# Rolling the windows of a three-part kernel into hardware loops, and moving a row scaling from GpSimd to ScalarE

## The chip, the cores and the metric

The kernel runs on one core of one Trainium2 chip. The metric is device time in microseconds (us). The engines are TensorE (PE, its weight loads are PEld), VectorE (DVE), ScalarE (ACT), GpSimd (POOL) and the DMA queue's SyncE (SP). Each engine works through its own instruction stream and meets the others only by waiting on semaphores.

## The reference

The input is 16 sequences of 256 positions with 128 channels. Four blocks follow each other, each on a layer norm of x and added to x: `M`, a state-space scan (Mamba-like); `F`, two layers of windowed attention with a gated MLP; `P`, an attention with squared scores and a decay; and `F` again. The part of `P` that the change touches, cut down:

```python
S = jnp.einsum('bhtd,bhsd->bhts', Q, K)                 # 16 heads of 8 channels
Tm = 2 * jnp.log(jnp.abs(S) + 1e-7) + jnp.log(scale)
Z = Tm + log_G[..., :, None] - log_G[..., None, :]      # masked to s <= t
P = jnp.exp(Z - Z.max(-1))                              # = ((|S|+eps) * e / rowmax)^2
y = einsum(P, V) / P.sum(-1)
```

## The kernel before

Work is written by hand in windows. In each of the phases M, F (layers 0 and 1), P and F (layers 0 and 1), one window advances three sequences at once: each step of the work has a stage 0, 1 or 2 (`M_STAGES`, `F_STAGES`, `P_STAGES`), and a window does stage 0 of one sequence, stage 1 of the sequence before and stage 2 of the one before that. A window of one engine is a list of step names in a fixed order (`M_ORDER`, `F_ORDER`, `P_ORDER`); nothing reorders them later. Buffers alternate with the parity of the window.

Synchronisation: a `Stages` object gives each engine three semaphores per phase, one per stage. `done(step)` adds one when a step ends; `at(i, step)` gives the semaphore and the count at which step `step` of sequence `i` has ended. A step begins with a few `wait_ge(*stages.at(i, ...))` calls: mostly the producer of its input first, and then the older readers of the buffer that it overwrites.

`run_windows` (line 83, for M and P) and `run_layers` (line 149, for F) are Python loops over 18 and 34 windows (16 sequences, 2 x 16 with both layers, and two windows to fill and drain). They write every window out: `i` is a Python number, every wait is against a constant, and every address is fixed. The program so has 6290 DVE, 6622 ACT, 1624 POOL and 14506 PE instructions ahead of lowering.

In P each sequence has 8 groups (row half t = 0 or 1, head group g = 0 to 3) of 4 heads, with n = 128 columns for t = 0 and 256 for t = 1. A group passes: PE `bc` and `s` (decay and scores into PSUM), ACT `e` (Exp, four activations with a per-row bias, line 1048) and `ab` (Abs, line 1055), DVE `u` (their product into `p_s`, line 1123), DVE `m` (row maximum, line 1128), DVE `rm` (its reciprocal, line 1133), POOL `n` (`p_s` times `p_rm`, line 1168, one instruction for t = 0 and two for t = 1), ACT `p` (Square, one wide activation, line 1062), PE `pT` (transposes), DVE `pe` (copy out) and PE `o`.

In F, `kn` (line 825), `qa` (831), `qb` (899, POOL), `qs` (838), `T` (639, PE), `Te` (743, ACT) form the rotary part, `s`, `nm`, `p`, `rs`, `pn`, `pT`, `pe`, `o` the attention, and `vv`, `rv`, `hn`, `w1`, `g`, `u`, `w2` the MLP. In M, each of the eight steps g is DVE `bx` (line 503) and DVE `h` (the scan, line 510).

Of the kernel before, what the change touches and what calls it, by code (L numbers as in the profile page):

```python
# [13 lines left out]
P = 128  # L14
F32 = mybir.dt.float32
BF16 = mybir.dt.bfloat16
ALU = mybir.AluOpType
# [65 lines left out]
def run_windows(eng, stages, step, count):  # L83


    n = 1 + max(stages.stage.values())

    def window(k, parity, live):
        for s in stages.order:
            lag = stages.stage[s]  # L90
            if lag in live:
                step(s, k - lag, (parity - lag) % 2)

    for k in range(1, count + n):
        window(k, k % 2, [lag for lag in range(n) if 1 <= k - lag <= count])

# [27 lines left out]
P_ORDER = {  # L124
# [24 lines left out]
def run_layers(eng, stages, step, count):  # L149
# [12 lines left out]
    for k in range(1, 2 * count + n):  # L162
        window(k, k % 2, [lag for lag in range(n) if 1 <= k - lag <= 2 * count], lambda lag: int(k - lag > count))


def build(nc, ins, out):
    with ExitStack() as ctx:
# [847 lines left out]
        def p_act(act, s, i, b):  # L1015
# [41 lines left out]
            elif k == "p":  # L1057
                t, g = a
                n = P * (t + 1)
                act.wait_ge(*p_before(pe_p, i, "pT", t, g, 2))  # L1060
                act.wait_ge(*pool_p.at(i, f"n{t}{g}"))
                op = nc.scalar.activation(p_p[:, g % 2, :, 0:n], p_s[:, g % 2, :, 0:n], ACT.Square)
            op.then_inc(*act_p.done(s))

        def p_dve(dve, s, i, b, z_at):
# [63 lines left out]
            elif k == "rm":  # L1129
                t, g = a  # L1130
                dve.wait_ge(*p_before(pool_p, i, "n", t, g, 2))
                dve.wait_ge(*dve_p.at(i, f"m{t}{g}"))
                op = nc.vector.reciprocal(p_rm[:, g % 2], p_m[:, g % 2])  # L1133
# [23 lines left out]
        def p_pool(pool, s, i, b, x_at):  # L1157
            k, a = s.rstrip("0123456789"), [int(x) for x in s[len(s.rstrip("0123456789")):]]
            if s == "x":
                pool.wait_ge(*dve_p.at(i, "y1"))  # L1160
                op = nc.gpsimd.tensor_tensor(seq(X, x_at), seq(X, x_at), p_y[:].rearrange("p t h d -> p (t h d)"), ALU.add)
            elif k == "n":
                t, g = a
                n = P * (t + 1)
                pool.wait_ge(*dve_p.at(i, f"rm{t}{g}"))
                for j in range(0, 4, 4 // (t + 1)):
                    q = slice(j, j + 4 // (t + 1))
# [217 lines left out]
```

## Time and profile before

| | us |
|---|---|
| three runs | 3163.86, 3172.86, 3172.94 (median 3172.86) |
| the profiled execution's own time | 3163.86 |
| its span in the trace | 3162.1 |
| PE / DVE / ACT / POOL busy | 2688.1 / 2503.4 / 2183.9 / 1576.6 |
| PEld busy | 1820.9 |

The phases follow each other: M starts its first window at about 32 us, the first F its first at 616, P at 1589 and the second F at about 2200. Between them lie layer norms of a dozen us. TensorE's granted clock is at or near full for most of the span. Busy times are read against the span of one phase, since each phase has another limit.

### The profile page before, as it was taken

How to read it: one execution, taken by the hardware profiler on the slowest of the kernel's cores; microseconds unless marked ns; L12 is line 12 of the kernel's file. 1: busy time of each engine (PE TensorE's matmuls, PEld its weight loads, DVE VectorE, ACT ScalarE, POOL GpSimd, SP SyncE). 2: the span in 40 equal slices, each digit the busy share in tenths (PEclk: the TensorE clock that was granted, in tenths of full speed). 3: DMA queues.
4: the chain of work that ended last, by engine and by line, in shares of the span. 5: the costliest groups of instructions: out<-in, count | busy, mean ns of one | idle time of the engine just before them, and what ended most of it. 6: DMA issues, size and time to landing. Idle time of an engine off the chain costs nothing. (4 is left out here: it accounts for less than half of the span.)

```text
span 3162.1 us, 55481 instructions
## 1 busy us (share of the span) xinstructions
PE 2688.1 (85%) x18784; PEld 1820.9 (58%) x18784; DVE 2503.4 (79%) x3831; ACT 2183.9 (69%) x5603; POOL 1576.6 (50%) x1265
## 2 busy tenths in 40 slices
PE   4888888579999999999579999995799998999996
PEld 2444444256666666666457777774466666666664
DVE  6999999767777777777569998997677777777774
ACT  5788888357776677767458888884577676776764
POOL 4666666445555455545323444343455454555542
PEclk9999999789999999999889999998899999999998
DMA  3000000000000000000000000000000000000000
GB/s 88 1 1 1 1 1 1 0 1 1 1 1 1 12 12 1 1 1 1 23 1 1 1 1 2 2 2 1 1 1 1 1 2 12 12 2 1 1 1 27
DMA packets 17236, 17.74 MB, mean 6 GB/s; under 512 B 3997, under 2 KB 14942, under 8 KB 16862
## 3 DMA queue, kind: packets, MB, share of 16 engines
q1 hardware_dynamic: 16958, 14.19, 1.5%
q8 instruction: 155, 2.54, 0.3%
q14 instruction: 123, 1.01, 0.1%
HBM read 12.09 MB, written 2.10 MB: 4 GB/s over the span
## 5 line engine op out<-in xcount | busy, mean ns | idle before, releaser
L907 POOL TENSOR_TENSOR f_p<-f_p,f_rs 128x512 f32<-128x512 f32 (+1 forms) x256 | 321.2, 1255 | 732.3 <-DVE f_rs L856 732.3
L899 POOL TENSOR_TENSOR f_qb<-f_kn,f_tab 128x512 f32<-128x512 f32 x256 | 444.7, 1759 | 172.5 <-DVE f_kn L825 172.5
L752 ACT ACTIVATE f_p<-pair,f_nm 128x128 f32<-128x128 f32 (+1 forms) x1024 | 389.9, 393 | 192.4 <-DVE f_nm L845 191.7
L548 POOL TENSOR_TENSOR m_hc<-m_h,m_c 128x512 f32<-128x512 f32 x256 | 328.8, 1306 | 171.1 <-DVE m_h L510 169.9
L1168 POOL TENSOR_TENSOR p_s<-p_s,p_rm 128x512 f32<-128x512 f32 x192 | 223.4, 1178 | 353.7 <-DVE p_rm L1133 353.7
L510 DVE TENSOR_TENSOR_SCAN m_h<-m_a,pair 128x1024 f32<-128x1024 f32 x128 | 292.1, 2282 | 2.9
L706 PE MATMUL bank<-f_hnT,f_w 128*128 128x256 f32 (+1 forms) x768 | 214.2, 402 | 81.1 <-DVE f_u L882 77.9
L815 DVE TENSOR_REDUCE f_ss<-f_sq 128x16 f32<-128x1024 f32 x128 | 155.2, 1213 | 138.8 <-ACT f_sq L723 138.7
L624 PE MATMUL pair<-f_wqkv,f_hT 128*128 128x512 f32 x512 | 255.9, 623 | 10.2 <-DVE f_kn L825 8.3
L408 PE MATMUL bank<-m_hc,ident 128*128 128x512 f32 x512 | 258.6, 651 | 4.9 <-POOL m_hc L548 4.9
L667 PE MATMUL pair<-ident,f_p 128*128 128x128 f32 x1536 | 244.5, 282 | 17.1 <-POOL f_p L907 6.9
L831 DVE TENSOR_TENSOR f_qa<-f_kn,f_tab 128x1024 f32<-128x1024 f32 x128 | 240.5, 1879 | 0.2
L466 ACT ACTIVATE m_a<-m_delta,m_A 128x255 f32<-128x255 f32 x512 | 216.0, 495 | 25.5 <-DVE m_h L510 24.4
L681 PEld LDWEIGHTS pair<-f_pT,f_v 128*64 128x64 f32 x3072 | 149.7, 136 | 141.6 <-issue 139.0
L845 DVE TENSOR_REDUCE f_nm<-pair 128x4 f32<-128x512 f32 (+1 forms) x256 | 208.6, 815 | 12.2 <-PE pair L654 10.1
L838 DVE TENSOR_TENSOR f_qa<-f_qa,f_qb 128x1024 f32<-128x1024 f32 x128 | 185.0, 1445 | 41.2 <-POOL f_qb L899 41.2
L654 PE MATMUL pair<-f_kT,f_qT 64*128 64x128 f32 (+1 forms) x2048 | 211.5, 325 | 0.0
L752 ACT ACTIVATION_READ_ACCUMULATOR f_p<-pair,f_nm 128x1 f32 x1024 | 207.9, 203 | 0.0
L639 PE MATMUL bank<-ident,f_qa 128*128 128x128 f32 x1024 | 162.9, 282 | 48.4 <-DVE f_qa L838 40.7
L706 PEld LDWEIGHTS bank<-f_hnT,f_w 128*128 128x128 f32 (+1 forms) x768 | 123.6, 181 | 139.5 <-DVE f_u L882 106.6
L681 PE MATMUL pair<-f_pT,f_v 128*64 128x128 f32 (+1 forms) x3072 | 197.9, 264 | 5.8 <-DVE f_pT L850 4.0
L667 PEld LDWEIGHTS pair<-ident,f_p 128*128 128x128 f32 x1536 | 168.3, 142 | 57.0 <-POOL f_p L907 34.0
(182 smaller groups left out, 6524.1 us busy)
## 6 DMA issues: line engine op xcount, KB each, us to landing
f_wqkv<-in_f_wqkv SPq DMA_DIRECT2D x4, 768.0 KB, 4.0
X<-in_x SPq DMA_DIRECT2D x16, 128.0 KB, 2.6
out_x<-X SPq DMA_DIRECT2D x16, 128.0 KB, 2.0
f_w<-in_f_w SPq DMA_DIRECT2D x4, 341.0 KB, 3.5
f_wo<-in_f_wo SPq DMA_DIRECT2D x4, 256.0 KB, 2.7
sel<-in_sel SPq DMA_DIRECT2D x1, 768.0 KB
f_w<-in_f_w SPq DMA_DIRECT2D x4, 192.0 KB, 3.3
p_wqk<-in_p_wqk SPq DMA_DIRECT2D x1, 512.0 KB
```

Of the source, the lines that this page charges most:

```text
L408: mm = nc.tensor.matmul(bank[1][:], ident[:], m_hc[:, g % 4, n].rearrange("p c l -> p (c l)"), start=g == 0 and n == 0, stop=g == NG - 1 a ...
L510: op = nc.vector.tensor_tensor_scan(m_h[:, g % 2].rearrange(flat), m_a[:, g % 2].rearrange(flat), pair[2][:], 0.0, ALU.mult, ALU.add)
L548: op = nc.gpsimd.tensor_tensor(m_hc[:, g % 4, n], m_h[:, g % 2, n], m_c[:, g % 2, n].unsqueeze(1).broadcast_to([P, EC, L]), ALU.mult)
L624: mm = nc.tensor.matmul(half(pair[0], n), f_hT[:, t * P:t * P + P], fw["wqkv"][:, n * 512:n * 512 + 512], start=True, stop=True)
L667: mm = nc.tensor.transpose(PT_PS[:, j * P:j * P + P], f_p[:, t, j, y * P:y * P + P], ident[:])
L681: mm = nc.tensor.matmul(OT_F[DH * e:DH * e + DH, c, q0:q1], f_v[:, b, y, h, :], w, start=y == 1 or t == 0, stop=y == 0, skip_group_check=True)
L706: mm = nc.tensor.matmul(bank[1][0:HR[c], n * L:n * L + L], fw["w1"][:, x * HID + c * P:x * HID + c * P + HR[c]], f_hnT[:], start=True, sto ...
L752: op = nc.scalar.activation(f_p[:, t, j, k0:k1], SC[:, j, k0:k1], ACT.Exp, bias=f_nm[:, t, j:j + 1], accum_out=f_sm[:, t, j:j + 1])
L831: op = nc.vector.tensor_tensor(f_qa[:, t].rearrange("p (x h) d -> p x h d", x=2), f_kn[:, t].rearrange("p (x h) d -> p x h d", x=2), f_tab ...
L899: op = nc.gpsimd.tensor_tensor(f_qb[:, t, :, o].rearrange("p (x h) d -> p x h d", x=2), f_kn[:, t, :, 32 - 32 * e:64 - 32 * e].rearrange(" ...
L907: op = nc.gpsimd.tensor_tensor(f_p[:, t, :, k0:k1], f_p[:, t, :, k0:k1], f_rs[:, t, :].unsqueeze(2).broadcast_to([P, 4, k1 - k0]), ALU.mult)
L1168: op = nc.gpsimd.tensor_tensor(p_s[:, g % 2, q, 0:n], p_s[:, g % 2, q, 0:n], p_rm[:, g % 2, q].unsqueeze(2).broadcast_to([P, 4 // (t + 1), ...
```

## The change

Three edits.

1. `run_windows` and `run_layers` become loops of the engine (`eng.Fori`). The first two windows and the last two stay written out (between the two layers of F as well), and 14 windows of each stretch become 7 rounds of a loop whose body is two windows. There are six such loops on each engine: M, F layer 0, F layer 1, P, and F twice again; 42 rounds in all, that hold 84 of the 104 windows. Inside a loop `i` is a register value, so each count waited for and each address that depends on `i` is computed in a register.
2. In P the step `n` on POOL is gone. ACT `p` takes `p_rm` as its per-row scale, which it can do for one head at a time: four activations in place of one. DVE `rm` now waits for the ACT `p` two groups before, as the POOL `n` did not exist any more.
3. `P_STAGES` and `P_ORDER` are other tables: DVE, PE and ACT do the same steps (but for `n`) in another order and with other stages.

```diff
@@ run_windows
-    for k in range(1, count + n):
-        window(k, k % 2, [lag for lag in range(n) if 1 <= k - lag <= count])
+    odd = (count - n + 1) % 2
+    for k in range(1, n + odd):
+        window(k, k % 2, range(min(k, n)))
+    with eng.Fori(0, (count - n + 1) // 2) as p:
+        for b in range(2):
+            window(2 * p + (n + odd + b), (n + odd + b) % 2, range(n))
+    for k in range(count + 1, count + n):
+        window(k, k % 2, range(k - count, n))
@@ P_STAGES, P_ORDER (one line of each engine's table)
-    "pool": "n00 n01 n02 n03 n10 n11 n12 n13 x"}
+    "pool": "x"}
...
@@ run_layers
-    for k in range(1, 2 * count + n):
-        window(k, k % 2, [lag for lag in range(n) if 1 <= k - lag <= 2 * count], lambda lag: int(k - lag > count))
+    for k in (1, 2):
+        window(k, k % 2, range(k), lambda lag: 0)
+    for layer in range(2):
+        with eng.Fori(0, (count - 2) // 2) as p:
+            for b in (1, 0):
+                window(2 * p + (layer * count + 4 - b), b, range(n), lambda lag: layer)
+        if layer == 0:
+            for k in (count + 1, count + 2):
+                window(k, k % 2, range(n), lambda lag: int(k - lag > count))
+    for k in (2 * count + 1, 2 * count + 2):
+        window(k, k % 2, range(k - 2 * count, n), lambda lag: 1)
@@ p_act
+                act.wait_ge(*dve_p.at(i, f"rm{t}{g}"))
                 act.wait_ge(*p_before(pe_p, i, "pT", t, g, 2))
-                act.wait_ge(*pool_p.at(i, f"n{t}{g}"))
-                op = nc.scalar.activation(p_p[:, g % 2, :, 0:n], p_s[:, g % 2, :, 0:n], ACT.Square)
+                for j in range(4):
+                    op = nc.scalar.activation(p_p[:, g % 2, j, 0:n], p_s[:, g % 2, j, 0:n], ACT.Square,
+                                              scale=p_rm[:, g % 2, j:j + 1])
@@ p_dve
             elif k == "rm":
                 t, g = a
-                dve.wait_ge(*p_before(pool_p, i, "n", t, g, 2))
                 dve.wait_ge(*dve_p.at(i, f"m{t}{g}"))
+                dve.wait_ge(*p_before(act_p, i, "p", t, g, 2))
@@ p_pool
-            elif k == "n":
...
-                    op = nc.gpsimd.tensor_tensor(p_s[:, g % 2, q, 0:n], p_s[:, g % 2, q, 0:n],
-                                                 p_rm[:, g % 2, q].unsqueeze(2).broadcast_to([P, 4 // (t + 1), n]), ALU.mult)
```

What a loop's body looks like, at three places. First VectorE in M, two of the eight pairs of `bx` and scan of a window. The names in brackets are the semaphores that an instruction and the pure waits ahead of it wait for (`m_dve_1` is VectorE's own). Before:

```order
L503 TENSOR_TENSOR pair<-m_dx,pair 128x1024 [waits m_dve_1,m_pool_1,m_pe_1]
L510 SCALAR_TENSOR_TENSOR m_h<-m_a,pair 128x1024 [waits m_pool_2,m_act_2,m_dve_1]
L503 TENSOR_TENSOR pair<-m_dx,pair 128x1024 [waits m_dve_1,m_pool_1,m_pe_1]
L510 SCALAR_TENSOR_TENSOR m_h<-m_a,pair 128x1024 [waits m_pool_2,m_act_2,m_dve_2]
L489 TENSOR_TENSOR m_r<-bank,m_bc 32x256 [waits m_act_1]
```

and now, in the loop (REGISTER_ALU and ISA rows are register operations, and each can carry one wait):

```order
L513 REGISTER_ALU
L515 REGISTER_ALU [waits m_pool_1,m_pe_1]
L516 TENSOR_TENSOR pair<-m_dx,pair 128x1024 [waits m_dve_1]
L519 REGISTER_ALU
L520 REGISTER_ALU [waits m_dve_2]
L521 REGISTER_ALU [waits m_act_2]
L523 SCALAR_TENSOR_TENSOR m_h<-m_a,pair 128x1024 [waits m_pool_2]
```

The scan's wait for the `bx` just ahead of it (`m_dve_2` or `m_dve_1`) was the last of its three, on the scan itself; it is now the first, and two register operations stand between it and the scan.

Second, VectorE in F, the rotary steps `kn` and `qa` and the MLP's `u1`. Before:

```order
L825 TENSOR_TENSOR f_kn<-pair,f_rn 128x1024 [waits f_pool_0,f_act_0]
L845 TENSOR_REDUCE f_nm<-pair 128x4 [waits f_act_1,f_pe_1]
L831 TENSOR_TENSOR f_qa<-f_kn,f_tab 128x1024 [waits f_pe_0,f_table,f_dve_0]
L882 SCALAR_TENSOR_TENSOR f_u<-bank,f_b,f_g 85x256 [waits f_act_2]
L838 TENSOR_TENSOR f_qa<-f_qa,f_qb 128x1024 [waits f_pool_0,f_dve_0]
```

and now, in the loop:

```order
L836 REGISTER_ALU
L837 REGISTER_ALU [waits f_act_0]
L838 TENSOR_TENSOR f_kn<-pair,f_rn 128x1024 [waits f_pool_0]
L855 REGISTER_ALU
L858 TENSOR_REDUCE f_nm<-pair 128x4 [waits f_act_1,f_pe_1]
L841 REGISTER_ALU
L843 REGISTER_ALU [waits f_table,f_dve_0]
L844 TENSOR_TENSOR f_qa<-f_kn,f_tab 128x1024 [waits f_pe_0]
L892 REGISTER_ALU
L895 SCALAR_TENSOR_TENSOR f_u<-bank,f_b,f_g 85x256 [waits f_act_2]
```

The work stands in the same order. The wait for the fresh input (`f_act_0` for `kn`, which is ACT's `rn`) was on the instruction, behind the older one; it is now on a register operation ahead of it.

Third, ScalarE in P, around one `p` (L1062 before, L1076 now). Before:

```order
L1048 ACTIVATE p_e<-pair,p_hgT 128x256 [waits p_dve_1,p_dve_0,p_pe_1]
L1048 ACTIVATE p_e<-pair,p_hgT 128x256 x3
L1055 ACTIVATE p_a<-pair 128x1024 [waits p_dve_1,p_pe_1]
L1062 ACTIVATE p_p<-p_s 128x1024 [waits p_pool_1,p_pe_1]
L1048 ACTIVATE p_e<-pair,p_hgT 128x128 [waits p_dve_1,p_dve_0,p_pe_0]
```

and now, in the loop:

```order
L1056 REGISTER_ALU
L1061 ACTIVATE p_e<-pair,p_hgT 128x256 [waits p_dve_1,p_dve_0,p_pe_1]
L1061 ACTIVATE p_e<-pair,p_hgT 128x256 x3
L1073 REGISTER_ALU
L1074 REGISTER_ALU [waits p_dve_1]
L1076 ACTIVATE p_p<-p_s,p_rm 128x256 [waits p_pe_1]
L1076 ACTIVATE p_p<-p_s,p_rm 128x256 x3
```

One wide activation that waited for POOL is now four that wait for VectorE's `rm`.

## Rows read from the trace of the kernel before

**Rows 1.** The page: busy us, share of the span, instructions.
```profile
PE 2688.1 (85%) x18784; PEld 1820.9 (58%) x18784; DVE 2503.4 (79%) x3831; ACT 2183.9 (69%) x5603; POOL 1576.6 (50%) x1265
```

**Rows 2.** Busy time by stretch: M, P and the second F.
```profile
core 0: us, PE busy (x) PEld busy (x) DVE busy (x) ACT busy (x) POOL busy (x), PEclk, DMA share, GB/s
60.00:580.00 520.00, 437.00 (x1587) 232.97 (x1587) 503.99 (x395) 424.48 (x874) 355.79 (x304) 0.92 0.00 1
...
1640.00:2120.00 480.00, 444.04 (x4206) 358.73 (x4204) 433.73 (x719) 389.73 (x817) 198.70 (x176) 1.00 0.01 2
2320.00:3040.00 720.00, 661.26 (x4857) 450.76 (x4856) 554.38 (x910) 508.02 (x1487) 374.69 (x285) 1.00 0.01 4
```

**Rows 3.** One line's instructions: min/median/max ns, first and last start (M, P).
```profile
L480 DVE TENSOR_SCALAR m_xr<-Z,m_rr x32: 273/750/1282, 31.7 to 522.2; 128x128 f32<-128x128 f32 x32
...
L1070 DVE TENSOR_SCALAR p_zc<-Z x16: 283/284/293, 1588.7 to 2117.3; 128x256 f32<-128x256 f32 x16
```

**Rows 4.** The chain that ended last, second F: start us, us, what.
```profile
2671.35 3.48 POOL f_qb L899 x2
...
3092.53 3.48 POOL f_qb L899 x2
```

**Rows 5.** The same chain, inside one window of F.
```profile
2719.95 0.17 DVE f_mv L871 x2
2720.12 0.07 issue
2720.19 1.18 POOL f_ve L911
...
2740.03 1.03 ACT f_sq L723
```

**Rows 6.** VectorE in order of time, M: start us, us.
```profile
302.75 1.21 DVE L503 TENSOR_TENSOR pair<-m_dx,pair 128x1024 f32<-128x1024 f32 x1
304.00 2.29 DVE L510 TENSOR_TENSOR_SCAN m_h<-m_a,pair 128x1024 f32<-128x1024 f32 x1
306.41 1.23 DVE L503 TENSOR_TENSOR pair<-m_dx,pair 128x1024 f32<-128x1024 f32 x1
```

**Rows 7.** TensorE in order of time, F.
```profile
2711.83 0.89 PE L681 MATMUL pair<-f_pT,f_v 128*64 128x128 f32 x16
```

**Rows 8.** ScalarE's groups by form: busy us, mean ns, idle before.
```profile
L466 ACT ACTIVATE m_a<-m_delta,m_A 128x255 f32<-128x255 f32 x512 | 216.0, 495 | 25.5 <-DVE m_h L510 24.4
...
L1048 ACT ACTIVATE p_e<-pair,p_hgT 128x256 f32<-128x256 f32 x256 | 99.4, 468 | 12.3 <-PE pair L980 11.5 <-PE pair L996 0.5
```

**Rows 9.** ScalarE in order of time, P.
```profile
1922.88 1.57 ACT L1048 ACTIVATE p_e<-pair,p_hgT 128x256 f32<-128x256 f32 x4
...
1925.22 1.08 ACT L1062 ACTIVATE p_p<-p_s 128x1024 f32<-128x1024 f32 x1
1926.17 1.17 ACT L1048 ACTIVATE p_e<-pair,p_hgT 128x128 f32<-128x128 f32 x4
...
1935.88 0.63 ACT L1062 ACTIVATE p_p<-p_s 128x512 f32<-128x512 f32 x1
```

**Rows 10.** Groups by form in P: GpSimd's scaling and VectorE's product.
```profile
L1168 POOL TENSOR_TENSOR p_s<-p_s,p_rm 128x512 f32<-128x512 f32 x192 | 223.4, 1178 | 353.7 <-DVE p_rm L1133 353.7
...
L1123 DVE SCALAR_TENSOR_TENSOR p_s<-p_a,p_e 128x1024 f32<-128x1024 f32 x64 | 85.7, 1339 | 7.9 <-ACT p_p L1062 7.9
```

**Rows 11.** VectorE in order of time, P: the same product twice.
```profile
1920.52 1.71 DVE L1123 SCALAR_TENSOR_TENSOR p_s<-p_a,p_e 128x1024 f32<-128x1024 f32 x1
...
1926.78 1.21 DVE L1123 SCALAR_TENSOR_TENSOR p_s<-p_a,p_e 128x1024 f32<-128x1024 f32 x1
```

**Rows 12.** DMA: queues that fetch instructions (packets, MB, share), a small load's landing.
```profile
q8 instruction: 155, 2.54, 0.3%
q14 instruction: 123, 1.01, 0.1%
...
f_b<-in_f_b SPq DMA_DIRECT2D x4, 3.0 KB, 2.5
```

More of the change, by code:

```diff
@@ L1157, in p_pool @@
         def p_pool(pool, s, i, b, x_at):
[L1158 to L1161, printed above, removed]
-            elif k == "n":
[L1163 to L1167, printed above, removed]
-                    op = nc.gpsimd.tensor_tensor(p_s[:, g % 2, q, 0:n], p_s[:, g % 2, q, 0:n],
-                                                 p_rm[:, g % 2, q].unsqueeze(2).broadcast_to([P, 4 // (t + 1), n]), ALU.mult)
-            op.then_inc(*pool_p.done(s))
+            pool.wait_ge(*dve_p.at(i, "y1"))
+            nc.gpsimd.tensor_tensor(seq(X, x_at), seq(X, x_at), p_y[:].rearrange("p t h d -> p (t h d)"),
+                                    ALU.add).then_inc(*pool_p.done(s))
         block = ctx.enter_context(nc.Block())
```

27 rows, old and new, of tables (P_ORDER, P_STAGES) are left out of this document.

## The prediction

> **What bounds the kernel now.** I read the page's shares first [rows 1]. PE is busy 85% and DVE 79%, and neither is an answer, since M, F and P have different limits. So the second view is busy time by stretch [rows 2], beside the length of a window in each phase. In M a window takes (522.2 - 31.7) / 15 = 32.7 us, in P (2117.3 - 1588.7) / 15 = 35.2 us [rows 3]; in F the same two POOL instructions come back in the chain after (3092.53 - 2671.35) / 15 = 28.1 us [rows 4].
>
> In M, DVE is busy 504 of 520 us, 97%: the engine sets the pace. In F, PE is busy 661 of 720 us (92%, 25.8 us of a window), DVE 77%, ACT 71%, POOL 52%. In P, PE has 444 of 480 us (92.5%, 32.6 us of a window), DVE 90% (31.8 us), ACT 81% (28.6 us), POOL 41% [rows 2]. F and P are thus held by PE plus the hand-overs that it can't hide, about 2.3 us of a window in F and 2.6 in P. The chain of F shows what those hand-overs are: it goes from engine to engine, DVE to POOL to ACT to PE and back, and an instruction whose input has just come starts 0.07 us after its producer's end [rows 5]. A hand-over so costs almost nothing today, and this is what the change touches most.
>
> **Edit 1, the loops.** They remove work from no engine. 84 of 104 windows go into loops: 14 in M, 56 in F, 14 in P. What they add, in three parts.
>
> (a) Register operations between the fresh wait and the work. Today the wait for the fresh input sits on the instruction itself, and the older waits, long met, ahead of it. In the loop the fresh wait comes first, on a register operation, and one or two register operations stand behind it. Those ahead of the fresh wait are hidden, since the engine is waiting or still at work; those behind it lie bare in each hand-over. The trace has no register operation, so I bound it. Below: 16 matmuls with their 16 weight loads go out in 0.89 us [rows 7], which is 0.028 us for one instruction slot. Above: a `bx` that has to pass a pure wait starts 0.12 us after the end of the scan before it (304.00 + 2.29 to 306.41) [rows 6]. I take 0.06 us, near the 0.07 us of a whole hand-over.
>
> In M, each scan starts 0.04 us after its `bx` ends (302.75 + 1.21 to 304.00) [rows 6], as its wait for it is the last. In the loop two register operations stand between that wait and the scan; with DVE 97% busy nothing takes this up. Eight scans x 2 x 0.06 = 1.0 us a window, x 14 = +13 us (7 to 27 by the bounds).
>
> In F, I count about 16 hand-overs in one turn of the chain (`mv`-`vv`-`rv`-`pn`, `qb`-`qs`-`T`-`Te`, `u`-`w2`, `xT`-`hT`-`qk`-`sq`-`ss`-`cl`-`lr`-`rn`-`kn`), each with one operation bare behind its fresh wait: 16 x 0.06 = 1.0 us a window, x 56 = +54 us (25 to 107). PE, at 92%, does not have the sequencer's lead to absorb them, since each of its groups begins with a wait.
>
> In P, DVE and ACT are in the same position, with the new work of edit 2 on top; I count the same 1.0 us a window, +14 us (7 to 27).
>
> (b) The end of a round: one register add, the branch, and a block of some three register operations at the top, five slots of 0.06 = 0.3 us, on each engine at about the same time: 42 x 0.3 = +13 us (5 to 25). The Trainium skill ("Advanced Engine Details and Errata", Control Flow Timing) puts a compare-and-branch at about 108 ns, which alone would be an estimate of 4.5 us for the 42 rounds; no run here shows it yet, and the sum would not move by more than 2 us.
>
> (c) Instruction fetch. Unrolled, 2.54 + 1.01 MB come through two queues that are busy 0.3% and 0.1% of the time [rows 12], so fetching hides behind the work today and the loops have nothing to win here. What a jump back costs is not in this trace. Below it is nothing (the body is still there). Above: each jump waits for a transfer of its own, and a load of 3 KB lands after 2.5 us [rows 12]; 42 x 2.5 = 105 us. I leave it at nothing in the sum and keep it as a rival.
>
> **Edit 2, the scaling.** POOL loses 12 instructions of 1.18 us a sequence, 14 us of a window [rows 10]. It sat idle before them, waiting for `rm`, so POOL is not what gains; the path of a group from `u` to `pT` gets shorter by 1.2 to 2.4 us. ACT pays. A group with t = 1 was one activation of 1.08 us; four with a per-row operand over 256 columns take 1.57 us by the nearest row, `e` [rows 9]: +0.49. For t = 0, 1.17 against 0.63: +0.54 [rows 9]. With four groups of each, +4.1 us. `e` reads PSUM and uses a bias; the activation that reads SBUF with a per-row scale has 495 ns against 468 [rows 8], so 16 x 0.027 = 0.4 us more: +4.5 us. ACT goes from 28.6 to 33.1 us of a window, above PE's 32.6 and DVE's 31.8.
>
> DVE is relieved a little: its `u` takes 1.71 us while POOL runs and 1.21 us otherwise, 1.34 in the mean [rows 10, 11], so 4 x 0.13 = 0.5 us a window. It was not the bound.
>
> **Edit 3, the new order.** It can at best place the work so that the busiest engine never waits: 33.1 us. Today's order leaves 2.6 us above the busiest engine. With the same 2.6 us I get 35.7 us; since two engines are now within 2% of each other, and each waits for the other, I add 0.4: 36.1 us, +0.9 a window. Bounds: -1.5 (33.7, almost no slack) and +3. Over 16 windows' worth of work: +14 us (-24 to +48).
>
> **The sum.** 13 + 54 + 14 + 13 + 14 = 108 us. It goes on the profiled execution, 3163.86 us: 3272 us. The median of the three runs is 3172.86, 9 us above that execution, and two of the three runs lie there; I forecast 3275 us, +3.2%. The lower bounds together (7 + 25 + 7 + 5 - 24 = +20) give 3184, the upper ones without fetch (27 + 107 + 27 + 25 + 48 = +234) 3398; both are unlikely as sums of ends. The likeliest case's own range is 3215 to 3345.
>
> **The rivals.**
>
> Fetch at each jump. The mechanism: an engine's body of a loop lies behind it when it jumps; if it has to be fetched again, the engine stands for up to 2.5 us [rows 12] per round, 42 times, and since the engines are coupled within a window, all stand. For it: the bodies are long, over 170 instructions on DVE and ACT in F and 300 in P. Against: the jump is one per two windows, and an engine with slack (DVE has 6 us a window in F) hides part. Its time: 3275 + 105 = 3380. The Trainium skill ("Runtime: NRT & Kernel Launch", Instruction fetch mechanics) says that a taken branch to a target outside the window of two 16 KiB pages forces a fetch before execution goes on; that is this rival, and no run here shows it yet. Chance 0.22.
>
> Faster: P wins more than the loops cost. The place is the stretch from `rm` to `p` in P, where a hop over POOL (1.2 to 2.4 us) goes away; if PE's 2.6 us of waits in a P window stem from that hop, the window falls to 33.5 us, 16 x -1.7 = -27 us, and if register operations are as quick as PE's slot and lie behind work in F, the loops cost +5. Time: 3172.9 - 22 = 3151. It decides as soon as P's window is below 34 us and F's is below 28.3. For it: the hop lies in the path of each of the eight groups. Against: ACT's 33.1 us leave hardly room, and in M and F nothing gets better. Chance 0.07.
>
> The loops are nearly free, and P is as before. The register operations would run while the engine is at its work, as most wait lists are met early. Then only (b) and a little of P remain: 3172.9 + 5 to +30, about 3190. Against: the fresh wait comes first in the code of nearly every step. Chance 0.13, of which 0.05 lies within 0.3%.
>
> **How the numbers follow.** 0.58 for the forecast, 0.22 fetch, 0.13 nearly free, 0.07 faster. A measurement of this kernel can tell about 0.3%, 9.5 us, from no change. Faster 0.07, same 0.05, slower 0.88. The range is 3190 to 3400: it leaves out the faster rival, the lower half of the nearly free one and the far end of fetch.
>
> **What would show it.** Right: F's window at about 29.1 us, M's at 33.7, P's at 37; scans that start 0.12 to 0.2 us after their `bx` in place of 0.04; ACT the busiest engine of P at some 33 us of a window; `p` in four pieces of about 1.6 us together; POOL nearly idle in P. For fetch: once in every second window a gap of over 1 us on one engine at the same place, and none in the windows that stay written out, which serve as a control in the same trace. Wrong: F's window unchanged, or a P window below 35 us.

## The result, and the profile after

The changed kernel takes 3254.43 us (median of four runs, 3251.75 to 3260.75) against 3172.9 us before: a ratio of 1.0267, 95% interval 1.0242 to 1.0291. The profiled execution took 3256.39 us, with a span of 3254.3 us against 3162.1 us. So the kernel is 2.7% slower; 92.2 us have to be placed.

The page of the changed kernel, its lines for busy time, for the queues that fetch instructions, and two of its groups:

```profile
PE 2733.6 (84%) x18784; PEld 1833.6 (56%) x18784; DVE 2491.6 (77%) x3831; ACT 2250.4 (69%) x5987; POOL 1345.4 (41%) x1073
...
q14 instruction: 102, 0.83, 0.1%
q8 instruction: 39, 0.64, 0.1%
...
L523 DVE TENSOR_TENSOR_SCAN m_h<-m_a,pair 128x1024 f32<-128x1024 f32 x128 | 292.1, 2282 | 17.6 <-DVE pair L516 12.1
...
L1076 ACT ACTIVATE p_p<-p_s,p_rm 128x256 f32<-128x256 f32 (+1 forms) x512 | 191.5, 458 | 21.8 <-DVE p_rm L1148 16.0
```

No engine has much more work than before [rows 1]: ACT has 66 us more, POOL 231 us less. The page doesn't say where 92 us went. One line stands out and turns out to be the most telling: q14 still carries 102 packets, though the program's text is far shorter than the unrolled one that needed 123 [rows 12].

The stretches come next (M, P, second F, the P stretch over some eleven windows):

```profile
core 0: us, PE busy (x) PEld busy (x) DVE busy (x) ACT busy (x) POOL busy (x), PEclk, DMA share, GB/s
60.00:580.00 520.00, 426.94 (x1562) 225.68 (x1561) 484.70 (x385) 418.54 (x858) 342.91 (x296) 0.95 0.00 0
1706.30:2140.00 433.70, 387.36 (x3434) 304.79 (x3433) 340.41 (x594) 374.89 (x938) 7.98 (x11) 0.95 0.00 1
2320.00:3040.00 720.00, 651.12 (x4732) 439.38 (x4730) 546.34 (x884) 489.51 (x1448) 359.90 (x275) 1.00 0.01 3
```

In M, DVE fell from 504 to 485 us of the same 520 [rows 2]: the engine that sets the pace now waits. In F, PE fell from 661 to 651 of 720. In P PE has 89% and ACT 86%, where PE had 92.5%; something stands still there. TensorE's granted clock in that stretch is 0.95, where it was 1.00.

From one phase's first instruction to the next's, M takes 13.7 us more than before, the first F 22.4, P 34.6 and the second F 21.5; they add up to the 92.2 us. The same by window, from the distance between one instruction's starts:

| window, us | before | changed kernel |
|---|---|---|
| M (mean) | 34.1 | 35.0 |
| F, in a loop | 28.08 | 28.93 and 28.53 in turn, mean 28.73 |
| F, written out | 28.08 | 28.06 to 28.10 |
| P | 35.4 | 34.60 and 40.8 to 43.7 in turn |

P is the surprise: every window without a jump back is 0.8 us shorter than before, every one with it 5.4 to 8.3 us longer. VectorE of the changed kernel at such a place, in order of time (start us, us, what, and in brackets the idle time before it and what ended it):

```profile
1740.57 0.49 DVE L1125 COPY p_v<-bank 128x128 f32<-128x128 f32 x2 [1.09 <-PE bank L975]
1743.85 1.23 DVE L1138 SCALAR_TENSOR_TENSOR p_s<-p_a,p_e 128x1024 f32<-128x1024 f32 x1 [2.80 <-issue]
```

"issue" says that no other engine was waited for. The branch lies exactly there: the loop's body on DVE ends after the copy of `v`, and the next round begins with `u`. ScalarE jumps at about 1728, and its gap is put down to another engine, which hides it:

```profile
1725.70 2.66 ACT L1076 ACTIVATE p_p<-p_s,p_rm 128x128 f32<-128x128 f32 x8
1730.65 1.02 ACT L1068 ACTIVATE p_a<-pair 128x1024 f32<-128x1024 f32 x1 [2.29 <-DVE p_pT L1154]
```

From the end of the branch to the next record of the engine's own sequencer it is 2.75 to 2.99 us on DVE and 2.86 to 3.09 us on ACT, at each of the six jumps back in P; in M and F it is 0.22 to 0.27 and 0.18 to 0.22 us. That is the picture of an instruction fetch, in one phase of three.

The stops aren't all that these windows contain. The same view over three of P's windows, from one copy `zc` to the next (the third has no jump back in it):

```profile
1800.30:1843.86 43.56, 37.23 (x316) 28.76 (x308) 30.39 (x55) 33.64 (x84) 0.72 (x1) 0.88 0.01 2
1878.46:1919.41 40.95, 34.50 (x316) 27.21 (x308) 30.23 (x55) 33.50 (x84) 0.72 (x1) 0.96 0.00 2
1919.41:1954.02 34.61, 32.99 (x316) 26.22 (x308) 30.32 (x55) 33.39 (x84) 0.73 (x1) 1.00 0.00 0
```

The granted clock is 0.96 and 0.88 in the long ones, so TensorE runs at its lower level, 1.2 GHz, for a part of them: the same 316 matmuls keep it busy for 37.2 and 34.5 us in place of 33.0. With the stops gone (experiment 9) the settled windows of P have 1.00 throughout.

F in the chain that ended last, with the gap between the windows that stay written out (2752.45 to 2780.51) and those in a loop:

```profile
2752.45 3.47 POOL f_qb L912 x2
2780.51 3.48 POOL f_qb L912 x2
2799.50 2.25 POOL f_qb L912
...
2828.22 2.25 POOL f_qb L912
...
2846.07 0.06 DVEq L169
2846.13 0.27 issue
2846.40 0.09 DVEq L169
...
2846.66 0.30 DVE f_zc L818
...
2850.94 1.03 ACT f_sq L736
2851.97 0.02 issue
2852.00 0.07 DVE f_ss L828
2852.06 0.05 issue
2852.11 0.05 DVEq L868
2852.16 0.07 issue
2852.22 0.05 DVEq L831
...
2857.01 2.25 POOL f_qb L912
```

28.06 us between the written-out windows, (2857.01 - 2799.50) / 2 = 28.76 us between those in a loop. DVEq is VectorE's sequencer at a register operation: 0.04 to 0.09 us each, 0.05 us of issue between them. They now are pieces of the chain, at the end of a round (L169) and behind a wait (L868, L831). Before, the chain had none of them [rows 5].

### The profile page after: what moved, and what is told of

It reads as the page before. It is cut to its first block and busy times, and to the rows that moved or that the text cites. A ratio compares the mean times of both kernels' runs of the same rounds, so it can differ in the third digit from the quotient of the medians.

```text
span 3254.3 us, 63725 instructions
## 1 busy us (share of the span) xinstructions
PE 2733.6 (84%) x18784; PEld 1833.6 (56%) x18784; DVE 2491.6 (77%) x3831; ACT 2250.4 (69%) x5987; POOL 1345.4 (41%) x1073
## 5 line engine op out<-in xcount | busy, mean ns | idle before, releaser
L1174 POOL TENSOR_TENSOR X<-X,p_y 128x256 f32 (+1 forms) x16 | 11.6, 726 | 618.7 <-DVE p_y L1168 618.7
L844 DVE TENSOR_TENSOR f_qa<-f_kn,f_tab 128x1024 f32<-128x1024 f32 x128 | 249.4, 1948 | 0.2
L1001 PE MATMUL pair<-p_kT,p_qT 128*128 128x256 f32 (+1 forms) x1024 | 199.0, 338 | 15.1 <-ACT p_a L1068 15.1
L1076 ACT ACTIVATE p_p<-p_s,p_rm 128x256 f32<-128x256 f32 (+1 forms) x512 | 191.5, 458 | 21.8 <-DVE p_rm L1148 16.0
```

Of the source, the lines that this page charges most:

```text
L844: op = nc.vector.tensor_tensor(f_qa[:, t].rearrange("p (x h) d -> p x h d", x=2), f_kn[:, t].rearrange("p (x h) d -> p x h d", x=2), f_tab ...
```

## The experiments

The ratio behind each time is to runs of the kernel before that were made beside the experiment; their medians are 3165.85 to 3167.78 us, 5 to 7 us under the 3172.9 above. Differences between two kernels are therefore read from the phases of their traces where it matters.

**1. Is it the fetch in P? Write P out.** The edit to the changed kernel is a branch in `run_windows`, taken by P alone, on all engines; M and F stay in loops.

```diff
+    if not rolled:
+        for k in range(1, count + n):
+            window(k, k % 2, [lag for lag in range(n) if 1 <= k - lag <= count])
+        return
```

> The changed kernel, but with the windows of P written out on every engine; M and F stay in loops. Fetch theory (in P, the loop bodies of VectorE and ScalarE don't stay in the engines' instruction memory, and each of 6 jumps back costs the difference between P's long windows, 41 to 44 us, and its short ones, 34.6 us): the long windows go, P gives back about 46 us, and the register operations in its other windows another 8 us; about 3200 us. Rival (the long windows come from the new order, which needs two windows to repeat): they stay, and the time is 3240 or more.

Measured: 3204.61 us (ratio to before 1.0126, 1.0109 to 1.0143), 50 us less than with P in a loop; P alone takes 596.6 us where it took 646.1. P's settled windows are 34.37 us.

**2. Edits 2 and 3 without a loop.** The changed kernel with `run_windows` and `run_layers` as they were before. The core of it:

```diff
-    with eng.Fori(0, (count - n + 1) // 2) as p:
-        for b in range(2):
-            window(2 * p + (n + odd + b), (n + odd + b) % 2, range(n))
...
+    for k in range(1, count + n):
+        window(k, k % 2, [lag for lag in range(n) if 1 <= k - lag <= count])
```

> No loops at all: the kernel before with the scaling moved to ScalarE and the new tables of P. My theory: M and F are as before (28.1 us a window in F), and P's window is at or a little under the 34.6 us of the changed kernel's short windows, against 35.4 before; about 3155 us (3140 to 3165), faster than both. Rival (ScalarE's 4.5 us more make P slower, and the short windows of the changed kernel only look short since the long ones let work pile up): P's window 36 us or more, 3185 us.

Measured: 3156.94 us (ratio 0.9967, 0.9954 to 0.9979): faster than both kernels. P's windows are 34.35 us against 35.40. P of this version in the view by stretch:

```profile
1640.00:2120.00 480.00, 458.36 (x4309) 367.26 (x4309) 421.21 (x742) 465.66 (x1175) 10.20 (x14) 1.00 0.01 2
```

ACT is busy 97%: 0.97 x 34.35 = 33.3 us of a window, the 33.1 that I had worked out. PE went to 95%. The window lies 1.0 us above its busiest engine, where the old one lay 2.6 above.

**3. The loops of M and F alone.** P's tables, steps and scaling are those of the kernel before, and P is written out with the branch of experiment 1, on each engine as here on ACT:

```diff
-                    run_windows(act, act_p, lambda s, i, b: p_act(act, s, i, b), NSEQ)
+                    run_windows(act, act_p, lambda s, i, b: p_act(act, s, i, b), NSEQ, rolled=False)
```

> M and F in loops as in the changed kernel, P wholly as in the kernel before (written out, scaling on GpSimd, old tables). My theory: M +14 us, both F together +44 us, P nothing: 3231 us. Rival (the coupling between phases matters, or part of the 58 us comes from the shorter program in general): outside 3220 to 3242 us.

Measured: 3220.13 us (1.0176, 1.0159 to 1.0193), at the low edge of what I expected; its span is 54 us over that of the kernel before, where I expected 58. P 35.39 us a window as before, F 28.94 and 28.54 in turn.

**4. The scaling on ACT under the old order.** The kernel before, with its tables less the steps `n`, and the scaling on ACT:

```diff
-                act.wait_ge(*pool_p.at(i, f"n{t}{g}"))
-                op = nc.scalar.activation(p_p[:, g % 2, :, 0:n], p_s[:, g % 2, :, 0:n], ACT.Square)
+                for j in range(4):
+                    op = nc.scalar.activation(p_p[:, g % 2, j, 0:n], p_s[:, g % 2, j, 0:n], ACT.Square,
+                                              scale=p_rm[:, g % 2, j:j + 1])
```

> No loops; the scaling moved to ScalarE, but P's tables as before, less the steps n. Theory 1 (the tables carry the gain of P, since ScalarE becomes the busiest engine and the old order has its work in the wrong places): P's window 36 to 37 us, about 3190 us. Theory 2 (taking the hop over GpSimd out is what shortens P, in any order): P's window near 34.5 us, about 3155 us.

Measured: 3199.33 us (1.0112, 1.0095 to 1.0129), P's windows 37.46 us. Edit 2 alone costs 2.1 us a window, edit 3 brings 3.1 back. So the new order isn't an extra: without it the move of the scaling is a loss.

**5. The order of the waits in F.** In F's four functions the lines of each step's `wait_ge` are written in reverse, so that the fresh one comes last. The register operations stay the same in number. The waits that stand alone don't: in a round's body ACT has 12 of them for 25 (191 instructions for 204), DVE 16 for 13 (183 for 180). One of some twenty places:

```diff
-                dve.wait_ge(*pe_f.at(i, "xT"))
-                dve.wait_ge(*pe_f.at(i - 1, "qk1"))
...
+                dve.wait_ge(*pe_f.at(i - 1, "qk1"))
+                dve.wait_ge(*pe_f.at(i, "xT"))
```

> The changed kernel, with the waits of every step of F in the reverse order, so that in the loop the older waits stand on the register operations and the wait for the fresh input is the last, on the instruction itself. Same number of register operations. Theory (a) (what costs in F is the register operation between the fresh wait and the work): F's window falls from 28.73 us most of the way to the 28.08 us of the windows written out, 56 x 0.5 = 28 us less, about 3226 us. Rival (it is the number of register operations on the sequencers, or the jump): F's windows stay at 28.7 us and the time within 5 us of 3254.

Measured: 3223.06 us (1.017, 1.0152 to 1.0189), 31 us less. Its chain in a loop of F:

```profile
2797.72 3.48 POOL f_qb L912 x2
...
2826.07 3.46 POOL f_qb L912 x2
...
2854.30 3.46 POOL f_qb L912 x2
```

28.35 and 28.23 us, a mean of 28.23 over the loop against 28.73. The windows that stay written out became slower, from 28.08 to 28.54: there the last wait sits on the instruction itself, and the fresh one belongs elsewhere. So the order of the waits moves a window by 0.5 us, in opposite directions in the two forms; what share of it in the loops is ACT's 13 waits fewer, no run separates. Not all of the 31 us is F's, which gives 23 of them by its phases (28 expected): the long windows of P went from 42.4 to 40.5 us, about 11 us, though nothing was changed there. I couldn't explain that then.

**6. Half the jumps in F.** Rounds of four windows.

```diff
-        with eng.Fori(0, (count - 2) // 2) as p:
-            for b in (1, 0):
-                window(2 * p + (layer * count + 4 - b), b, range(n), lambda lag: layer)
+        with eng.Fori(0, (count - 2) // 4) as p:
+            for j in range(4):
+                window(4 * p + (layer * count + 3 + j), 1 - j % 2, range(n), lambda lag: layer)
```

> The changed kernel, with four windows of F in a round in place of two: 3 rounds a layer and 2 more windows written out, so 12 jumps fewer over all and 8 windows fewer in loops. The bodies of VectorE and ScalarE in F grow to some 350 instructions, over the 300 of P. Fetch theory (a body past what the instruction memory holds is fetched again in each round): each of the 8 jumps back that are taken in F, and page changes inside the bodies, cost 3 to 8 us, the time rises to 3290 to 3340 us. Rival (a jump costs the same whatever the body, and P's long windows have another cause): it falls by some 5 us to 3249.

Measured: 3229.54 us (1.0196, 1.0178 to 1.0214). The expectation missed by over 60 us, its rival (3249 us) by 20, and this miss was the best lead. (Seven rounds became three in four loops, so 16 jumps went, not the 12 of the expectation.) F's jumps now cost 2.7 to 3.0 us on DVE and 2.3 to 2.5 on ACT, and the windows behind them take 30 to 32 us. But in the second loop of the first F DVE jumps in 0.25 us, with the same body, 350 instructions long. And P, where nothing was changed, jumps in 0.2 us everywhere, its windows at 34.6 and 34.8. A cost that depends on the length of the body alone can't do either. What differs is where the body lies in its engine's stream.

**7 and 8. Which engine's jump?** P written out on ACT and DVE alone, then on DVE alone, with the branch of experiment 1 (`rolled=False` in those engines' calls, as in experiment 3).

> The changed kernel, with P written out on ScalarE and VectorE alone; TensorE and GpSimd keep their loops. Fetch theory: the long windows are due to these two engines (their 8 KB fetches repeat in each round, TensorE's 16 KB ones don't), so all 46 us come back, and the time is within 4 us of that of P written out on all engines. Rival (TensorE's body of over 1000 instructions is what is fetched): the long windows stay, over 3240 us.

> The changed kernel, with P written out on VectorE alone. If VectorE's fetches carry the long windows (it stood 2.7 us at the jump and 3.3 us in mid body in the round at 1806 us): two thirds of 46 us come back, about 3220 us. If ScalarE's jump (3.1 us, at another time than VectorE's) carries them: less than 20 us come back, 3237 us. If the two cover each other: nearly nothing comes back, 3250 us.

Measured: 3201.35 us (1.0106, 1.0089 to 1.0122) and 3223.13 us (1.0174, 1.0156 to 1.0192). With both engines out, all of the 50 us are back (P takes 593.5 us), so PE's and POOL's jumps cost nothing. With DVE alone out, 31 us are back (P takes 613.9 us); ACT's jump, still 2.9 to 3.2 us, keeps the rest.

**9 and 10. Is it where the body lies?** From the positions of all bodies in experiments 1 to 8 I formed a rule: these two engines' instructions come in blocks of 128, since a packet of q14 holds 8 KB; a body that touches three blocks stays, one that touches four is fetched again at each jump. P's body, some 300 instructions, touches three or four, according to where it begins. In experiment 6 ACT's body of 390 instructions is too long for three blocks (384), and it was fetched again in all four loops; DVE's of 350 isn't, and it stayed in one of four. To test it, idle increments of a semaphore that nobody waits for go ahead of ACT's and DVE's programs, 50 or 128 of them:

```diff
+            for _ in range(50):
+                act.sem_inc(padding, 1)
...
+            for _ in range(50):
+                dve.sem_inc(padding, 1)
```

> The changed kernel with 50 semaphore increments that nobody waits for at the very start of ScalarE's and of VectorE's program, where both wait for the first loads. Nothing else moves, but every loop body lies 50 instructions further on. Theory (instructions are fetched in blocks of 8 KB, 128 instructions; a body within three blocks stays, one that touches four is fetched again in each round; P's bodies of 300 touch four now and would touch three when shifted by 50): P's long windows vanish, its jumps take 0.2 us and not 2.8 us, about 3207 us. Rival (a body of 300 is too long wherever it lies, and their absence in the kernel with four windows a round had another cause): 3254 us as before.

> The same with 128 increments, one whole block of 8 KB. Block theory: the bodies of P lie in their blocks exactly as in the changed kernel, the long windows stay, 3254 us (up to 3260 with the longer start). Rival (any shift, or the increments themselves, changes the timing so that the long windows go): about 3207 us as with 50.

Measured: 3206.14 us (1.0131, 1.0114 to 1.0148) and 3261.29 us (1.0291, 1.0272 to 1.031). A hundred instructions that do nothing make the kernel 48 us faster; 128 on each engine, a whole block, give nothing. Blocks of 256, two of them kept, would not do this: a body of 300 that fits in two when moved by 50 would fit when moved by 128 too. The same place on VectorE with 50 in front:

```profile
1734.92 0.49 DVE L1126 COPY p_v<-bank 128x128 f32<-128x128 f32 x2 [1.09 <-PE bank L976]
1735.64 1.23 DVE L1139 SCALAR_TENSOR_TENSOR p_s<-p_a,p_e 128x1024 f32<-128x1024 f32 x1 [0.23 <-issue]
```

and the page's line of this version for q14:

```profile
q14 instruction: 42, 0.34, 0.0%
```

2.80 us of issue became 0.23, and 102 packets became 42: 60 fewer, ten for each of the six jumps. P's windows are 34.61 and 34.82. Experiment 5's riddle is solved as well: its DVE jump in P costs 2.7 us, its ACT jump 0.2, as F's shorter code had moved ACT's body, and its q14 has 71 packets.

**11. All that was learned, with everything in loops.** Fresh waits last in F and P, the wait for `bx` last on M's scan, and bodies moved (44 increments on DVE, 4 on ACT).

```diff
-                dve.wait_ge(*dve_m.at(i, f"bx{g}"))
                 dve.wait_ge(*act_m.at(i, f"a{g}"))
+                dve.wait_ge(*dve_m.at(i, f"bx{g}"))
```

> All loops kept, with both remedies: the waits of every step of F and P in reverse, and in M the scan's wait for its own bx as the last of its three; P's bodies shifted so that they touch three blocks. If the register operation behind the fresh wait and the refetch are all that the loops cost but for the jumps: F as in the run with F's waits reversed (28.23 us a window on average), P at 34.4 us a window, M 0.3 us or more a window below the changed kernel's 35.0; about 3170 us, which is the time of the kernel before with the loops kept. If M's or P's windows don't move by the order of waits, 3178 us or more.

Measured: 3183.98 us (1.0057, 1.004 to 1.0073), 14 us above what I expected. F (28.23) came. P's windows, 34.56 and 34.78, are 0.3 us above the 34.4 expected and only 0.05 below experiment 9, where P's waits stand in the old order (though P's bodies have 32 separate waits fewer on DVE and 16 on ACT). M didn't come either: 34.9 us a window. VectorE there:

```profile
307.64 1.22 DVE L517 TENSOR_TENSOR pair<-m_dx,pair 128x1024 f32<-128x1024 f32 x1
309.37 2.29 DVE L524 TENSOR_TENSOR_SCAN m_h<-m_a,pair 128x1024 f32<-128x1024 f32 x1 [0.51 <-ACT m_a L480]
...
315.46 1.23 DVE L517 TENSOR_TENSOR pair<-m_dx,pair 128x1024 f32<-128x1024 f32 x1
316.72 2.29 DVE L524 TENSOR_TENSOR_SCAN m_h<-m_a,pair 128x1024 f32<-128x1024 f32 x1
...
321.18 0.69 DVE L511 SCALAR_TENSOR_TENSOR m_delta<-pair,m_t 128x512 f32<-128x512 f32 x1 [0.46 <-ACT m_t L473]
```

The scan follows its `bx` after 0.03 us again (315.46 + 1.23 to 316.72), as before the change [rows 6]. In the changed kernel the same pair read

```profile
302.51 1.23 DVE L516 TENSOR_TENSOR pair<-m_dx,pair 128x1024 f32<-128x1024 f32 x1
303.96 2.29 DVE L523 TENSOR_TENSOR_SCAN m_h<-m_a,pair 128x1024 f32<-128x1024 f32 x1 [0.22 <-DVE pair L516]
```

with a gap of 0.22. The gap is closed and the window hasn't moved: DVE now waits for ACT instead, 0.51 us at one scan and 0.46 us at `delta`.

**12. The other steps of M.** The version of experiment 11, and in 16 further steps of M, of all engines, the fresh wait is written last (`abs`-`exp`-`ln`-`delta` and the path from `xr` on). Two of them:

```diff
-                act.wait_ge(*act_m.at(i, "exp"))
                 act.wait_ge(*dve_m.at(i - 1, "delta"))
+                act.wait_ge(*act_m.at(i, "exp"))
...
-                dve.wait_ge(*act_m.at(i, "ln"))
                 dve.wait_ge(*act_m.at(i - 2, f"a{M_LAST}"))
+                dve.wait_ge(*act_m.at(i, "ln"))
```

> The version before this (all loops, fresh waits last in F and P, the scan's own wait last in M, bodies moved) took 3183.98 us and left M's window at 34.9 us, though its scans start 0.03 us after their bx. Here the 16 other steps of M whose fresh wait stood first have it last. If M's loss is wait order on the way from x to delta (ScalarE's abs, exp, ln, then VectorE's delta, for which VectorE now waits 0.46 us), M's window falls from 34.9 to about 34.3 us and the time by some 9 us to about 3175. The rival: the loss in M is in what no order can hide (ScalarE's activations `a`, whose fresh wait was last all the time, and the end of a round); then M's window stays at 34.9 and the time at about 3184.

Measured: 3172.59 us (ratio 1.0023, 1.0014 to 1.0032). M's stretch of it:

```profile
60.00:580.00 520.00, 438.10 (x1598) 232.74 (x1596) 503.47 (x395) 426.96 (x877) 356.03 (x305) 0.93 0.00 0
```

DVE is back at 503 of 520 us, as before the change [rows 2]; M's windows, from one writing back of x to the next, take 33.5 to 34.3 us until the last two, where they took 33.8 and 34.4 in turn. M takes 1.5 us more than before, the two F 8.7 and 8.3, P 10.6 less: 7.9 us in all. With all 84 windows still in loops this is within 0.3% of the kernel before, 82 us faster than the changed kernel, and only by the order of waits (which also sets how many of them stand alone) and 48 idle instructions. The fastest version stays the one of experiment 2, with nothing in loops.

## Why the prediction was right, and where it was not

It said slower, 3275 us, 3190 to 3400. The direction held and the total is 21 us off, but not by five good terms: the errors of several cancel.

*Register operations behind the fresh wait, F.* The mechanism is shown by experiment 5 and by the sequencer's pieces in the chain. The term was mis-sized: 54 us plus F's share of the end of a round, 28 x 0.3 = 8, make 62; F lost 44. Of these the 56 windows in loops have 36, or 0.65 us a window against 1.0 + 0.15; the rest lies in the windows written out and behind the last window's start in each F, where the granted clock was lower too (0.77 and 0.83, before 0.82 and 0.86). A slot is longer than my 0.06 us: in the chain one takes 0.04 to 0.09 us and some 0.05 us of issue, and two of them widen the scan's gap in M by 0.18 us. So the count of 16 bare hand-overs was too high by more than the total shows. I had argued that PE has no lead to take them up; some are taken up, and which, no run shows.

*The same in M.* 13 us were forecast and 2 for the ends of its rounds; 13.7 came, of which 2.2 lie before the first sequence is written back (at 93.9 us before, at 96.1 now; at 96.0 in experiment 2, which has no loop). The window of 32.7 us that I started from was a mean with the short first ones in it; the settled ones take 34.1, and 0.9 more now, against 1.0 forecast. The scan's gap went from 0.04 to 0.22 us, just above the 0.12 to 0.2 that I had named, and eight times 0.18 would be 1.4 us. So the reasoning was incomplete. I priced the scans alone, because DVE was the bound. Experiment 11 closed the gaps and won nothing; experiment 12, with the gaps closed and the other steps' waits turned, won it all. It looks as if two paths, DVE's own row of instructions and the way over ACT to `delta` and `a`, had grown by nearly the same. What experiment 12 would give with the scan's wait left as it was, no run shows.

*The end of a round.* 0.3 us on each engine was right as a size on DVE and ACT: 0.2 to 0.27 us from the branch to the next record, a branch of about 0.05 us ahead of it. With the fresh waits last (experiment 5) a pair of F's windows takes 0.3 us more than written out, 2 x (28.23 - 28.08). The difference of F's two kinds of windows isn't this price: it is 0.4 us in the changed kernel and 0.75 in experiment 5. The branches in F, by line and engine (ns least/median/most, first and last start):

```profile
L169 PEldq COMPARE_BRANCH  x28: 76/215/225, 744.3 to 3190.9; - x28
L169 DVEq COMPARE_BRANCH  x28: 50/56/63, 744.4 to 3191.0; - x28
L169 ACTq COMPARE_BRANCH  x28: 40/45/45, 747.7 to 3193.8; - x28
```

The Trainium skill ("Advanced Engine Details and Errata", Control Flow Timing) states about 108 ns for a compare-and-branch; here it is 45 to 56 ns on ACT and DVE and 215 ns on PE. The sum doesn't depend on it.

*Instruction fetch.* This step failed. I set it to nothing, with a rival in which all 42 rounds pay up to 2.5 us. Neither is what happens: 36 jumps back are taken, the 30 in M and F cost nothing of it, and the six in P cost 2.75 to 3.1 us on each of two engines at different times, and a pair of windows is longer by 47 / 6 = 7.8 us. The 47 us are P of the changed kernel (646.1 us) less P of experiment 9 (599.0 us). The two stops by themselves are some 5.3 us longer than the short jumps; the lower clock in the long windows, 0.88 to 0.96, is part of the rest, but how large a part no run separates. The rival's mechanism was right and its extent wrong. I named "the bodies are long, over 300 in P" as a reason and did not ask what separates 300 from 170. The sign that I set for it, a gap of over 1 us in every second window, stands in P and there alone.

The Trainium skill ("Runtime: NRT & Kernel Launch", Instruction fetch mechanics) has a taken branch outside the window of two 16 KiB pages force a fetch. The trace bears out that a jump can force a fetch, but not that window. On ACT and DVE, whose packets are of 8 KB, a body that touched three such blocks stayed, and one that touched four did not; the measurement decides. PE's bodies, the longest of all, showed no refetch: q8 has 39 packets in the changed kernel and 39 in experiment 9.

*Edits 2 and 3.* This step failed too, and on the other side. ACT at 33.1 us a window was right (33.3), so was its place as the busiest engine, the idle POOL, and `p`: in the changed kernel four pieces take 1.70 us against some 1.6. ScalarE there, in order of time:

```profile
1747.45 1.70 ACT L1076 ACTIVATE p_p<-p_s,p_rm 128x256 f32<-128x256 f32 x4 [2.60 <-DVE p_rm L1148]
...
1753.89 1.57 ACT L1061 ACTIVATE p_e<-pair,p_hgT 128x256 f32<-128x256 f32 x4
```

What was wrong is what I put on top of it. I kept the 2.6 us of slack of the old order and added 0.4, hence 36.1. The new order leaves 1.0: 34.35. My lower bound, 33.7, allowed it, and by my own sign, a P window below 35 us, the step is wrong; I had no reason from a row for taking the upper half, and the old slack was a property of the old order, with a hop over POOL in each group. Experiment 4 shows that the old order under the new work would have been worse than my figure, 37.46. The term of +14 should have been about -17 (P of experiment 2 takes 594.6 us, before 611.5), though the whole kernel won only 9 us in the timed runs. In its profiled execution M and the two F together took 11 us more than before, with the same settled windows. 2 of them lie before M's first sequence is written back, and 8 behind the last window's start in each F, where TensorE's granted clock was lower. Before, for the first F, and in experiment 2:

```profile
1488.90:1588.70 99.80, 58.88 (x423) 41.47 (x421) 57.72 (x141) 41.74 (x116) 37.89 (x27) 0.82 0.06 18
...
1490.70:1595.80 105.10, 64.39 (x423) 45.67 (x421) 57.74 (x142) 41.80 (x116) 37.83 (x27) 0.75 0.06 17
```

Why the clock fell earlier there, no run shows. The starts of P's windows, by the copy `zc` (16 of them, first and last start), in the changed kernel:

```profile
L1085 DVE TENSOR_SCALAR p_zc<-Z x16: 284/286/295, 1624.8 to 2185.6; 128x256 f32 x14, 128x256 f32<-128x256 f32 x2
```

in experiment 9:

```profile
L1086 DVE TENSOR_SCALAR p_zc<-Z x16: 286/286/293, 1621.8 to 2137.2; 128x256 f32 x14, 128x256 f32<-128x256 f32 x2
```

in experiment 2:

```profile
L1070 DVE TENSOR_SCALAR p_zc<-Z x16: 286/287/295, 1595.8 to 2106.3; 128x256 f32<-128x256 f32 x16
```

and in experiment 4:

```profile
L1071 DVE TENSOR_SCALAR p_zc<-Z x16: 281/282/294, 1590.8 to 2149.0; 128x256 f32<-128x256 f32 x16
```

Over fifteen windows these are means of 37.4, 34.4, 34.0 and 37.2 us (each with the phase's first interval, which is shorter), against 35.2 before [rows 3]. 37.4 (changed kernel) and 37.2 (experiment 4) look alike and have nothing in common: in the first every second window is long, in the second every one. I had forecast "P's window at 37". The mean came out at 37.4, for a reason that I had set to nothing, while the reasons that I had given for it gave 34.4 to 34.8. The mean of a phase that contains jumps must be taken apart before it confirms anything.

*Register operations in P.* 14 us forecast. Experiments 1 and 9 differ in P's loop, without fetch: windows of 34.37 against 34.61 and 34.82, 0.35 us each, times 14 = 5 us. The order of the waits, which moved F, gave P only 0.05 us a window (experiment 11).

Together: F oversized by 18 us, M by 1, P's register operations with its ends of rounds by 12 (14 + 2 against 599.0 - 594.6 = 4), edits 2 and 3 by 31 (14 against -17). That is 62 us too much, against 47 us of fetch that was missing, and the sum of 108 came out 16 above the 92.2 measured. That the total came near is luck.

What stays open: the windows of experiment 5 without a jump take 27.85 us, less than the 28.08 of the written-out kernel, and I don't know why. In experiment 11 the choice of 44 and 4 increments was not compared with other placements, and 17 us in F remain in experiment 12 against the kernel before: 0.15 us x 56 = 8 us stand in the loops, 2 in the windows written out up to the last window's start, where, by experiment 5, the fresh wait last is the worse order, and 6 behind that start, where the granted clock was lower (0.77 and 0.84 in the two F, 0.82 and 0.86 before).

## What to carry to other kernels

Where a loop turns waits into register operations, write the wait that comes last in time last in the code; in written-out code try the other order, and measure each form by itself. After rolling a loop, compare a window with the jump against one without, and look at the instruction queue's packets: if they grow with the rounds, try the same kernel with some idle instructions in front before judging the loop. When work moves to another engine, the slack of the old order says nothing of the new one; time the move with the old order and with the new.

## What the runs showed of the hardware

A jump back cost 0.16 to 0.3 us or 2.7 to 3.2 us on VectorE and ScalarE, and nothing in between except 2.3 to 2.5 us on ScalarE in experiment 6. The same program takes 3254 or 3206 us, depending on 50 idle instructions ahead of it, and 3261 with 128. In all the bodies of these two engines in these runs the short cost goes with at most three blocks of 128 instructions (8 KB) touched, the long one with four; the blocks' origin I only know to within some 25 instructions.

A register operation in a hand-over takes 0.04 to 0.09 us on VectorE's sequencer with 0.05 us around it, and in F the order of the waits around it was worth 0.5 us in a window of 28 us.
